# Attention layer: factor and shift of keys and queries applied in ScalarE's copy instead of on GpSimd

**Profiler page.** The page is one execution under the profiler, slowest core; times in us unless marked ns, Lnnn a source line. Parts: engine busy times, 40 slices in busy tenths (PEclk is TensorE's granted clock), DMA queues, the critical chain, the costliest instruction groups (busy, mean ns, idle before and its releaser), DMA issues. The chain is left out here.

```text
span 1476.9 us, 29704 instructions
## 1 busy us (share of the span) xinstructions
PE 1124.1 (76%) x10496; PEld 728.5 (49%) x10496; DVE 948.5 (64%) x2959; ACT 805.0 (55%) x1818; POOL 690.1 (47%) x679
## 2 busy tenths in 40 slices
PE   3799999873567789888995666466678889888753
PEld 2566676652123356555654554243235556555552
DVE  6478778672656677887726785656576787775231
ACT  4665666453155568776772333222566677766532
POOL 5334454454422336655347676531135445645452
PEclk8699999996577799999997989666888999999877
DMA  8000000002221344444222020202224334442133
GB/s 264 2 2 2 2 2 2 2 1 64 86 68 54 108 141 140 148 129 138 66 87 75 24 65 26 77 4 87 77 77 134 114 127 143 151 128 80 59 101 103
DMA packets 116337, 116.69 MB, mean 79 GB/s; under 512 B 9288, under 2 KB 100040, under 8 KB 116040
## 3 DMA queue, kind: packets, MB, share of 16 engines
q1 hardware_dynamic: 101488, 74.84, 16.4%
q0 software_dynamic: 11008, 36.81, 7.7%
q10 hardware_dynamic: 3696, 3.15, 0.7%
HBM read 73.01 MB, written 42.15 MB: 78 GB/s over the span
## 5 line engine op out<-in xcount | busy, mean ns | idle before, releaser
L2270 DVE TENSOR_REDUCE NM<-bank 128x2 f32<-128x512 f32 x512 | 339.6, 685 | 182.9 <-PE bank L1717 179.0
L1238 ACT ACTIVATE PBS<-bank 128x512 f32<-128x512 f32 x512 | 295.3, 602 | 206.7 <-PE bank L1711 204.3
L1711 PE MATMUL bank<-QS,KS 50*128 50x256 bf16 x1024 | 196.3, 292 | 103.9 <-DVE NM L2270 42.4
L869 POOL TENSOR_TENSOR rs<-ve,half 128x4 f32<-128x4 f32 x88 | 91.8, 1044 | 387.1 <-DVE ve L2177 282.9
L1717 PE MATMUL bank<-KS,QS 48*128 48x256 bf16 x1024 | 208.1, 307 | 26.5 <-DVE NM L2270 16.2
L1711 PEld LDWEIGHTS bank<-QS,KS 50*128 50x128 bf16 x1024 | 67.1, 97 | 232.7 <-issue 109.9
L1689 PE MATMUL bank<-PBS,V 128*32 128x256 f32 x2048 | 157.9, 432 | 1.4 <-ACT PBS L1238 1.4
L978 POOL DMA_INDIRECT scr_x<-XS,POS x64 | 63.8, 997 | 81.8 <-DVE POS L2232 62.9
L1717 PEld LDWEIGHTS bank<-KS,QS 48*128 48x128 bf16 x1024 | 66.3, 99 | 56.1 <-DVE NM L2270 40.9
L1689 PEld LDWEIGHTS bank<-PBS,V 128*32 128x32 f32 x2048 | 57.8, 118 | 59.7 <-issue 33.3
L1213 ACT ACTIVATE HB<-bank,W 128x128 f32<-128x128 f32 x256 | 74.3, 392 | 19.7 <-PE bank L1650 19.7
(11 more groups left out here) (319 smaller groups left out, 2580.6 us busy)
## 6 DMA issues: line engine op xcount, KB each, us to landing
QS<-scr_q SPq DMA_DIRECT2D x64, 192.0 KB
KS<-scr_k SPq DMA_DIRECT2D x56, 192.0 KB
XD<-scr_x SPq DMA_DIRECT2D x16, 448.0 KB, 4.0
scr_q<-PQ SPq DMA_DIRECT2D x32, 192.0 KB, 2.0
scr_k<-PQ SPq DMA_DIRECT2D x28, 192.0 KB, 2.1
scr_q<-PQ SPq DMA_DIRECT2D x32, 128.0 KB, 1.9
scr_y<-YB SPq DMA_DIRECT2D x16, 256.0 KB, 2.3
scr_k<-PQ SPq DMA_DIRECT2D x28, 128.0 KB, 1.9
```

Of the source, the lines that this page charges most:

```text
L869: pool.tensor_tensor(rs_[:, :], ve_[:, :], half[:, 0:ve_.shape[1]], ALU.pow).then_inc(rstd_sem, 1)
L1238: act.activation(PB[i % PB_SLOTS][:, :, :], bank[1 + i % 2][:, :].rearrange("p (k t) -> p k t", k=2), ACT.Exp).then_inc(A.e, 1)
L1711: last_s = pe.matmul(bank[1 + s % 2][:, k * T:(k + 1) * T], KS[1 - par][r, b, s // 2, k * P:(k + 1) * P], QS[1 - par][r, b, s // 2, :], st ...
L2270: dve.tensor_reduce(NM[:, 2 * b + qt, h:h + 3:2], bank[3 + i % 2][:, :].rearrange("p (u t) -> p u t", u=2), AX_X, ALU.max, negate=True).th ...
```

**Timings so far.**

- time before: 1481.51 us, median of 3 runs (1477.14 to 1488.04)
- the profiled execution: 1478.7 us, of which the span of the core's trace is 1476.9 us
- PE busy: 1124.1 us, 76%
- DVE busy: 948.5 us, 64%
- ACT busy: 805.0 us, 55%
- POOL busy: 690.1 us, 47%
- PE, mean granted clock: 0.86 of full speed

**Reference program.**

```
def _proj_ln(x, W, b, g, beta):
    y = jnp.einsum('blc,cd->bld', x, W) + b
    mu = jnp.mean(y, axis=-1, keepdims=True)
    var = jnp.var(y, axis=-1, keepdims=True)
    return (y - mu) * jax.lax.rsqrt(var + EPS) * g + beta
values = _proj_ln(input_sequence, Wv, bv, gv, betav)
k = _proj_ln(input_sequence, Wk, bk, gk, betak)
q = _proj_ln(input_sequence, Wq, bq, gq, betaq)
scores = jnp.einsum('blc,bLc->blL', k, q)
attn = jax.nn.softmax(scores, axis=-1)
out = jnp.einsum('blL,bLc->blc', attn, values)
return out + input_sequence
...
x = x + _L1_attn_ref(_layernorm(x, axis=-1), ...)
```

**Modification.** GpSimd no longer multiplies and adds over all 12 blocks of a pair but over the 4 blocks of values. The keys' and queries' factors and shifts are applied in ScalarE's copy of the turned tiles, where the channel is the partition: `Identity` with a scale and a bias that are both columns of a new tile `gains` (128x6: factor of keys, queries, values, shift of keys, queries, values; the two of the values aren't read). TensorE's turn of keys and queries waits for VectorE's `V.norm12` instead of GpSimd's `V.kqv`. `gains` is made once, by two new VectorE instructions near the start of the linear-attention layer: the six rows times the identity matrix (into `XD`, unused then), and a sum along the rows.

```
         RAW = PBS[:, 0:TP * 3 * P].rearrange("p (t k c) -> p t k c", t=TP, k=3)
         st12 = sb("st12", [P, 12, 6])
+        gains = sb("gains", [P, 6])
...
+        gained = sem("gained")
...
             def attn(run, xp):
-                def rows3(name):
-                    k = ROW[name]
-                    return over(R[:, k:k + 3, :].rearrange("p (o k) c -> p o (k c)", o=1), [P, TP, 3 * P])
-
...
                     if piece == "norm":
                         pool.wait_ge(V.norm12, q + 1)
-                        w = KQV[par][:, :, :, :].rearrange("p t k c -> p t (k c)")
-                        pool.tensor_tensor(w, w, rows3("agk"), ALU.mult).then_inc(V.g, 1)
+                        w = KQV[par][:, :, 2, :]
+                        pool.tensor_tensor(w, w, row4("agv"), ALU.mult).then_inc(V.g, 1)
                         pool.wait_ge(V.g, q + 1)
-                        pool.tensor_tensor(w, w, rows3("aek"), ALU.add).then_inc(V.kqv, 1)
+                        pool.tensor_tensor(w, w, row4("aev"), ALU.add).then_inc(V.kqv, 1)
...
                             if q == 0:
                                 act.wait_ge(A.pv, 32 * PAIRS)
+                                act.wait_ge(gained, 2)
                             if q > 0:
                                 act.wait_ge(V.s, q * 2)
-                            act.activation(kqT[h][:, :], bank[pair_bank(q) + h][:, :], ACT.Copy).then_inc(V.kqc, 1)
+                            act.activation(kqT[h][:, :], bank[pair_bank(q) + h][:, :], ACT.Identity,
+                                           scale=gains[:, h:h + 1], bias=gains[:, 3 + h:4 + h]).then_inc(V.kqc, 1)
...
                     if piece == "kq":
-                        pe.wait_ge(V.kqv, q + 1)
+                        pe.wait_ge(V.norm12, q + 1)
...
                         last.then_inc(halved, 1)
+                        k = ROW["agk"]
+                        dve.tensor_tensor(XD[:, 0:6, :], R[:, k:k + 6, :], over(wt("ident").unsqueeze(1), [P, 6, P]),
+                                          ALU.mult).then_inc(gained, 1)
+                        dve.wait_ge(gained, 1)
+                        dve.tensor_reduce(gains[:, :], XD[:, 0:6, :], AX_X, ALU.add).then_inc(gained, 1)
```

**Outcome.** New time over old: 0.9928, so faster.

The changed kernel takes 1469.8 us (median of 20 runs, 1459.7 to 1480.4) where the kernel before, beside it, takes 1481.2 (1475.4 to 1492.4). The ratio is 0.9928, with a 95% interval from 0.9909 to 0.9947: 0.7% faster, 8 to 13 us. The two profiled executions differ by 12.2 us of span (1476.9 and 1464.7).

The account below looks back on a forecast made before the run. No engine is full; waits that end last, notably TensorE's for GpSimd, bound the layer. Gains 3.2 + 4.3 + 0.5 - 0.4 + 1.1 = 8.7 us give 1470.0 or 1472.8; forecast 1471.5, range 1463 to 1480.5.

Parts of the forecast that it names:

- The prices: Each GpSimd instruction from 3.43 to 1.28 us, 35 us of GpSimd freed; each ScalarE copy from 0.60 to about 0.80.
- Pair 0, 3.2 us: TensorE's turn 3.8 us sooner, VectorE's chain 1.6; meeting at L2344, they gain 3.2 us, bounds 1.6 and 3.8.
- Pair 2, 4.3 us: Way to pair 4's tokens shortens by GpSimd's saving, 4.3 us; bounds 6.1, and 3.0 if TensorE's clock falls.
- Pair 5, 0.5: VectorE's L2408, 0.71 us beside GpSimd's L1056, returns to 0.17: 0.5 us gained.
- pair 6, -0.4: Longer copies directly ahead of pair 6's scores cost 0.4 us; nothing there waits for GpSimd.
- pair 7, 1.1: TensorE's 1.46 us wait for GpSimd goes, the longer copies cost 0.4: 1.1 us gained.
- the sum of the lower bounds: Whole layer: 1.6 + 3.0 + 0 - 0.5 + 0.6 = 4.7, less 0.5 for the setup: 4.2 us, giving 1477.3.
- The setup, 0: Two new VectorE instructions at the linear-attention layer's start, together 2 us, covered by waits: nothing counted, 0.5 without cover.
- a rival (2 to 3 us more from the clock: TensorE keeps the upper clock in pair 0, VectorE finds room in pair 2: 14 us gained, 1465; chance 0.13.
- GpSimd's sooner instructions: First rival: they stretch VectorE's small instructions in pair 0, 2.6 to 3.8 us back; about 1476, chance 0.22.
- The one on L638 and L2382 being held: VectorE's L638 and L2382 held once more by 1.28 in pairs 0 and 2: gain 6.2, time 1474; no separate chance.
- The slower case: Third rival: clock falls in pairs 2, 3 and 4, costing 5.4 us a pair: 7.5 us slower, 1489; chance 0.05.

Follow-up runs that it names:

- second executions: The kernel before and the changed kernel, each run unchanged once more with a profile: 1481.8 and 1467.6 us, ratios 1.0021 and 0.9924.
- long_pool: Changed kernel with three idle additions ahead of each GpSimd piece, restoring about the old length; turns still wait for VectorE alone: 1470.5 us, ratio 0.9947.
- long_wait: Changed kernel with GpSimd's idle additions and TensorE's turns waiting for GpSimd's last piece again: 1480.4 us, ratio 1.0014.
- plain_copy: Changed kernel with the keys' and queries' factor and shift left out of ScalarE's copies: 1475.6 us, ratio 0.9957.
- again_plain: The plain_copy kernel run once more: 1474.0 us, ratio 0.9954.
- defer2: Changed kernel with pair 2's two GpSimd pieces moved behind the powers of pair 3's and pair 4's statistics: 1473.4 us, ratio 0.9950.
- one half alone: Changed kernel with only TensorE's turns waiting for GpSimd's last piece again: 1471.6 us, ratio 0.9934; the other half is long_pool.

**Why the prediction was right.**

The time of 1469.8 us lies 1.7 us below the 1471.5 forecast, and within the range. Its sum was 8.7 us; the medians say 11, the layer's own part of the traces 10.9. The steps that the prediction named are there, but that the time is so near is in part luck: of the 10.9 us, 7.3 are theirs, and 3.6 are what passes of TensorE at another clock gained and lost. By its steps:

**The prices.** GpSimd's instruction 1.27 us for the 1.28 said; GpSimd is 35.2 us less busy, for 35. ScalarE's copy takes 0.77 us for the 0.80 said: each of the two columns costs 0.09, where the prediction had 0.08 and 0.125. By the Trainium skill's ScalarE: Activation LUTs, section What ACT_TABLE_LOAD costs, the time of an ACTIVATE grows by some 93 ns for each per-partition operand; the traces agree, with (774 - 596) / 2 = 89 ns (596 is the mean of the 16 copies before).

**Pair 0, 3.2 us.** Measured 3.15 up to main 0 in the first executions, 2.6 between the second ones (3.03 less 0.40). The waits are as said: the turn begins 4.0 us sooner against the layer's start, the addition into X, L2344, has neither its wait nor its stretch and ends 3.8 us sooner. But TensorE then waits 3.2 us for VectorE's sums, so the turn's 4.0 us don't come through:

```profile
PE bank L1665 <- DVE YB L2163: 3.2, 1, 3.2
```

Where the projection of pair 2 begins, 1.8 us are left (827.28 less 824.74, less 0.75), 1.2 between the second executions, near the bound of 1.6 that the prediction gave for VectorE's chain alone. The other 1.35 come in the projection itself, the first row before, the second after:

```profile
827.28 4.54 PE L1894 MATMUL bank<-W,QS 128*128 128x384 f32 x8 [1.71 <-ACT QS L1338]
```

```profile
824.74 3.19 PE L1894 MATMUL bank<-W,QS 128*128 128x384 f32 x8 [2.21 <-ACT QS L1336]
```

The granted clock is 0.54 from 828 to 831 us before, and 1.00 from 825 to 828 after. So the step was mis-sized: the waits gave 1.8 of the 3.2, and a pass at 2.4 GHz the rest. That the sum came to 3.15 is luck.

**Pair 2, 4.3 us, with 3.0 as the lower bound if the clock falls in the new gap.** Measured 4.0 up to the tokens of pair 4 (7.17 less 3.15). Ahead of them TensorE now waits 3.88 us, the new gap; behind them 1.15 us went back, since pair 4's projection ran at 1.2 GHz (granted clock 0.50 from 862 to 868): 5.85 us where it had taken 4.95. So the way ended at the lower bound, 2.9, by the mechanism named there. long_pool shows that this gain is GpSimd's length and not the wait: the 6.1 us of TensorE's wait were worth nothing by themselves.

**Pair 5, 0.5; pair 6, -0.4; pair 7, 1.1.** VectorE's held instruction gave 0.54 (5.48 us ahead of it, 6.02 at the next tokens). Pair 6's copies cost 0.36. In pair 7 the wait of 1.46 us is gone, and the copies cost 0.17 there, as only the second one is waited for: 1.3. Together with 1.8, 3.9 and 0.1 us between main 0 and main 1 these are the 7.3 us. (The 0.6 that stands for pair 7 in the sum of the lower bounds is worked out nowhere; 1.46 less 0.5 is 1.0.)

**The setup, 0.** Right: the exponential did not move against what stands ahead of it, and long_wait, which has the new setup, is 1.0014 of before (0.9985 to 1.0044).

**What the sum didn't have** is TensorE's clock. Pair 2's projection gained 1.35 us, pair 4's lost 1.15 with its tokens' turn, pair 6's lost 1.28 (5.77 for 4.49), pair 7's gained 0.57, main 6 gained 1.72 (3.77 to 2.05) and the scores of pair 7 gained 1.79; small passes bring some 0.6 more, and the balance is 3.6 us gained. I had such a gain as a rival (2 to 3 us more from the clock, with the scores of pair 7 as the example), not in the forecast. The second executions of the two kernels have main 6 and the scores at the same levels as the first. Nor does taking the waits away suffice for these two passes: plain_copy and again_plain have them removed as well, and lose main 6 and the scores again. What does set the clock there, and with it a third of the whole gain, is not shown.

**The rivals.** GpSimd's sooner instructions stretched nothing large in pair 0; its statistics took 0.17. The one on L638 and L2382 being held was right as a mechanism (its gain should read 8.7 - 2.6 = 6.1, not 6.2). The kernel before shows it already, beside GpSimd's L1016, in a row that the prediction didn't use:

```profile
919.37 3.06 DVE L638 TENSOR_SCALAR WK<-X,mv,rs 128x128 f32<-128x128 f32 x4 [0.57 <-POOL rs L869]
```

The four normalisations take 3.06 us there, and as much in the changed kernel, so this held nothing more; in defer2 it cost 3.13 us for 1.12. The slower case did not come: of the passes of pairs 2 to 4 that it had at 1.2 GHz, the turns, scores and mains stayed at 2.4, and where the projections of pairs 4 and 6 ran at 1.2 throughout, other passes rose.

**What to carry to other kernels.**

When two edits both make a result ready sooner (less work on the producer, and a consumer that waits for an earlier point), undo each alone and both together: here, by the medians of the ratios, one half alone kept 9.8 us and the other 7.8 (its interval reaches down to 3.3), and with both undone nothing was kept. A long wait in the profile isn't the price of its removal: the 6.1 us wait was worth nothing by itself, and the gain of that pair came through a queue behind the same instructions and through VectorE's small instructions held by them. Before GpSimd's elementwise work is moved, look at which of VectorE's instructions it will stand beside; the next section lists which were held. And look at the clock of each pass before a gain is booked to a wait: in pair 0 the sum was right to 0.1 us while over 1 us of it came from the clock.

**What the runs showed of the hardware.**

- VectorE and GpSimd hold each other up. A 128x12 statistics instruction of 0.17 us takes 3.16 to 3.28 beside a GpSimd multiplication or addition of 3.43 and 1.13 to 1.24 beside one of 1.28, and ends within 0.04 us of it. Four normalisations of 128x128, 1.12 us, take 3.13. The other way round, GpSimd's L1031 takes 1.65 us instead of 1.27 where VectorE's L2189 began 0.17 us ahead of it (changed kernel, 811.6 us).
- Not all of VectorE's instructions were held. Held were additions and multiplications of two SBUF operands (L2408, L2411, L2344), and TENSOR_SCALAR from SBUF to SBUF (L2413, L638). Not held were additions of a bank and an SBUF row (0.56 us), reductions out of a bank (0.69 us) and out of SBUF (the changed kernel's L2192 at 812.33, 0.69 us), and the batch-norm statistics (2.42 us for 12), though these read SBUF. By the Trainium skill's SBUF — State Buffer, section on the two separate sides, the port pair that the two engines share is locked for the full instruction, for VectorE's instructions with two SBUF inputs or in a two-port mode; the runs agree for GpSimd's multiplications and additions, the 128x128 normalisations included.
- They don't agree for GpSimd's powers. Beside the power over 128x12, 2.3 us long, VectorE's L634 takes its 0.17 us (before, 791.70) and the addition L2311 of two SBUF operands over 128x512 its 0.68 (before, 864.91), each with over 1 us of the power still to come. In none of the 14 traces does a power hold one of VectorE's instructions.
- TensorE's clock was at another level in some passes from kernel to kernel. For main 6 and the scores of pair 7 the level was the same in both executions of each of four kernels, and for others (pair 0's turn, pair 2's projection) it was not. Between main 6 and main 7 this was worth 3.5 to 4 us, a third of the whole effect of the change, and a kernel with less work was slower by its median twice.
- The 780 us ahead of the layer, the same program but for the setup, differ by up to 11 us between executions; comparisons of traces need a start of their own.
